# Four-layer graph network, last pair of the attention layer: masks first, sums and one division on VectorE, end graph by graph

**Trace summary.** How to read it: one execution, slowest core, us unless ns; L and a number is a source line. 1 busy time by engine, 2 the same in 40 slices (tenths; PEclk the granted TensorE clock), 3 DMA queues, 4 the chain that set the end, 5 groups by cost and what they waited for, 6 DMA issues and landing times.

```text
span 753.8 us, 22983 instructions
## 1 busy us (share of the span) xinstructions
PE 709.9 (94%) x6938; PEld 657.7 (87%) x6938; DVE 627.1 (83%) x2650; ACT 564.8 (75%) x1896; POOL 474.5 (63%) x610
## 2 busy tenths in 40 slices
PE   6999999998999999779998999999999999999995
PEld 5999999997777777679997899999999999999984
DVE  5888778776899999869998888888888888888863
ACT  3665655653778787747663899999999999999985
POOL 2445445445678778478884766667666766667652
PEclk9999999999999999879999999999999999999999
DMA  7323300000000000000000000000000000000001
GB/s 233 86 84 86 96 14 0 0 0 1 2 0 2 1 2 0 2 1 0 0 0 1 3 29 28 28 28 14 28 28 28 28 15 28 28 28 28 14 30 43
DMA packets 21682, 20.15 MB, mean 27 GB/s; under 512 B 2432, under 2 KB 21632, under 8 KB 21632
## 3 DMA queue, kind: packets, MB, share of 16 engines
q1 hardware_dynamic: 19440, 18.16, 7.6%
q10 hardware_dynamic: 2192, 1.44, 0.7%
HBM read 11.21 MB, written 8.39 MB: 26 GB/s over the span
## 4 chain that ended last, share of the span: by engine, by line
PE 76%; DVE 16%; issue 4%; ACT 1%; POOL 1%; DMA 1%; DVEq 0%; POOLq 0%; ACTq 0%
PE bank L253 43%; PE bank L1083 7%; PE bank L1075 5%; PE bank L1093 4%; PE bank L323 4%; PE bank L153 4%; PE bank L233 3%; PE bank L333 3%; DVE stats L116 3%; DVE xs L854 2%; DVE masked_e L830 2%; DVE leaky_e L835 2%; DVE att L848 2%; DVE small L838 2%; PE bank L243 1%
## 5 line engine op out<-in xcount | busy, mean ns | idle before, releaser
L1152 ACT ACTIVATE prob<-wide,small 128x128 f32<-128x128 f32 x512 | 199.0, 395 | 20.0 <-DVE small L1236 20.0
L1201 POOL TENSOR_TENSOR prob<-prob,small 128x512 f32<-128x512 f32 x128 | 133.3, 1041 | 104.3 <-DVE small L1250 104.3
L142 POOL TENSOR_TENSOR rstd<-vare,mhalf 128x2 f32<-128x2 f32 x128 | 88.8, 694 | 64.9 <-DVE vare L131 64.9
L1236 DVE CUSTOM_DVE_ANT_0 wide<-bank,mbias 128x128 f32<-128x128 f32 x512 | 116.0, 283 | 9.3 <-PE bank L1075 9.3
L224 POOL TENSOR_SCALAR xn<-xs,nmean,rstd 128x256 f32<-128x256 f32 x186 | 102.4, 561 | 12.8 <-POOL rstd L142 10.8
L116 DVE BATCH_NORM_STATS2 stats<-xs 128x6 f32<-128x256 f32 (+1 forms) x256 | 95.5, 415 | 5.8 <-DMA xs<-in_x_dram 4.7
L1152 ACT ACTIVATION_READ_ACCUMULATOR prob<-wide,small 128x1 f32 x512 | 98.4, 192 | 0.0
L1159 ACT COPY probT<-bank 128x512 f32<-128x512 f32 x128 | 72.1, 588 | 6.3 <-PE bank L1083 5.3
L1083 PE MATMUL bank<-ident,prob 128*128 128x128 f32 x512 | 73.9, 276 | 1.9 <-POOL prob L1201 1.9
L490 POOL TENSOR_TENSOR rnorm<-norm,mhalf 128x2 f32<-128x2 f32 x32 | 22.1, 691 | 79.9 <-ACT relsq L431 79.9
L1083 PEld LDWEIGHTS bank<-ident,prob 128*128 128x128 f32 x512 | 57.0, 140 | 8.9 <-issue 5.9
(11 more groups left out here) (136 smaller groups left out, 1795.9 us busy)
## 6 DMA issues: line engine op xcount, KB each, us to landing
out_dram<-xs SPq DMA_DIRECT2D x32, 256.0 KB, 2.1
xs<-in_x_dram SPq DMA_DIRECT2D x29, 256.0 KB, 2.7
xs<-in_x_dram ACTq DMA_DIRECT2D x1, 512.0 KB, 7.2
xs<-in_x_dram ACTq DMA_DIRECT2D x1, 256.0 KB, 4.0
wq<-in_L_gnn_Wq_dram SPq DMA_DIRECT2D x1, 256.0 KB, 3.6
wk<-in_L_gnn_Wk_dram ACTq DMA_DIRECT2D x1, 256.0 KB, 4.9
wv<-in_L_gnn_Wv_dram SPq DMA_DIRECT2D x1, 256.0 KB, 5.5
w<-in_L_gnn_W_dram SPq DMA_DIRECT2D x1, 256.0 KB, 7.3
```

Of the source, the lines that this page charges most:

```text
L142: nc.gpsimd.tensor_tensor(rstd[:, b, :], vare[:, b, :], mhalf[:, :], ALU.pow).then_inc(rstd_ready, 1)
L1152: ins = nc.scalar.activation(prob[:, r, i, :], wide[:, r, i, :], ACT.Exp, bias=nmax[r][:, i:i + 1], scale=-1.0, accum_out=rsum[r][:, i:i + 1])
L1201: nc.gpsimd.tensor_tensor(prob[:, r, :, :], prob[:, r, :, :], rinv[r].unsqueeze(2).to_broadcast([128, QUAD, N]), ALU.mult).then_inc(prob_r ...
L1236: nc.vector.tensor_tensor_reduce(out=wide[:, r, i, :], in0=SS[r][:, i * N:(i + 1) * N], in1=mbias[:, :], scale=-1.0, scalar=3e38, op0=ALU. ...
```

**Old kernel.**

- median of 3 runs: 755.95 us (754.49 to 757.42)
- the profiled execution: 755.72 us, its span 753.8 us
- busy share of the span: PE 94%, DVE 83%, ACT 75%, POOL 63%
- 735 to 740 us: PE, DVE, ACT, POOL busy: 3.91, 3.70, 4.86, 1.43 of 5 us
- 740 to 745 us: 2.97, 2.21, 4.48, 3.98 of 5 us
- 745 to 750 us: 2.90, 0.69, 1.17, 0.00 of 5 us

**Reference program.**

```python
def _L3_gnn_ref(x, adj, Wq, bq, Wk, bk, Wv, bv, Wo, bo):
    q = (x @ Wq + bq).reshape(b, n, H, HD)
    k = (x @ Wk + bk).reshape(b, n, H, HD)
    v = (x @ Wv + bv).reshape(b, n, H, HD)
    scores = jnp.einsum('bqhd,bkhd->bhqk', q, k) / jnp.sqrt(jnp.float32(HD))
    scores = scores + (1.0 - adj)[None, None, :, :] * -1000000000.0
    attn = jax.nn.softmax(scores, axis=-1)
    out = jnp.einsum('bhqk,bkhd->bqhd', attn, v).reshape(b, n, d)
    return out @ Wo + bo
...
h = jnp.maximum(_layernorm(x, axis=-1), 0.0)
x = x + _L3_gnn_ref(h, adj, ...)
```

**Modification.** Only the last pair (`LAST` = 31) and what is left of the two before it are ordered anew.

- VectorE masks all four units of the last pair in a row; ScalarE copies the transposes of pair 30 ahead of the last pair's exponentials.
- The row sums of units 2 and 3 come from a VectorE reduction over the exponentials; ScalarE reads no accumulator for these two.
- VectorE divides unit 3 and copies the transpose of unit 0.
- `project_o` of pairs 29 and 30 writes the bank `TQ`, free by then.
- The last pair is attended into two banks, a graph in each; the split, the projection, the update and the store run graph by graph.
- The bias is added to the last pair's x one period earlier.

```diff
--- before.py
+++ after.py
@@ -1042,6 +1042,12 @@
             def has(p, low, high=PAIRS):
                 return not isinstance(p, int) or low <= p < high
 
+            LAST = PAIRS - 1
+            last_pt_ready, half_done, half_high, half_low = sem("l3_last_pt_ready"), sem("l3_half_done"), sem("l3_half_high"), sem("l3_half_low")
+            half_y, sum_step = sem("l3_half_y"), sem("l3_sum_step")
+            last_prob_ready = sem("l3_last_prob_ready")
+            last_o, last_y = (SS[3], SS[2]), (SS[0], SS[1])
+
             @block.tensor
             def _(pe):
                 def turn(p, b):
@@ -1077,15 +1083,21 @@
                     ins.then_inc(s_done, 1)
 
                 def turn_prob(p, r):
-                    pe.wait_ge(prob_ready, R * p + r + 1)
-                    pe.wait_ge(pt_ready, since(R * p + r - 1))
+                    last = isinstance(p, int) and p == LAST
+                    if last and r == 3:
+                        pe.wait_ge(last_prob_ready, 1)
+                        pe.wait_ge(pt_ready, R * LAST + 1)
+                    else:
+                        pe.wait_ge(prob_ready, R * p + r + 1)
+                        if not last or r < 2:
+                            pe.wait_ge(pt_ready, since(R * p + r - 1))
                     for i in range(QUAD):
                         ins = nc.tensor.transpose(PT[r % 2][:, i * N:(i + 1) * N], prob[:, r, i, :], ident[:, :])
                     ins.then_inc(pt_done, 1)
 
                 def attend(p, b):
                     pe.wait_ge(pt_ready, R * p + R)
-                    pe.wait_ge(x_done, since(p))
+                    pe.wait_ge(x_done, p - 1 if isinstance(p, int) and p == LAST - 1 else since(p))
                     for g in range(2):
                         for c in range(C):
                             for r in range(R):
@@ -1095,25 +1107,44 @@
                                                        start=True, stop=True)
                     ins.then_inc(o_done, 1)
 
-                def project_o(p):
+                def attend_last():
+                    pe.wait_ge(pt_ready, R * LAST + 3)
+                    for g in range(2):
+                        for c in range(C):
+                            for r in range(R):
+                                h = c * R + r
+                                ins = nc.tensor.matmul(last_o[g][HD * r:HD * (r + 1), c * N:(c + 1) * N],
+                                                       valb[LAST % 2][:, g, HD * h:HD * (h + 1)], probT[:, r, g * C + c, :],
+                                                       start=True, stop=True)
+                        ins.then_inc(half_done, 1)
+
+                def project_last():
+                    for g in range(2):
+                        pe.wait_ge(half_low, g + 1)
+                        split_product(last_y[g][:, 0:D], lambda k, c: oTs[k][:, g, c, :],
+                                      lambda k, c: wo3[k][:, c, :]).then_inc(half_y, 1)
+
+                def project_o(p, ps=YY):
                     pe.wait_ge(o_ready, p + 1)
                     for g in range(2):
-                        ins = split_product(YY[:, g * D:(g + 1) * D], lambda k, c: oTs[k][:, g, c, :],
+                        ins = split_product(ps[:, g * D:(g + 1) * D], lambda k, c: oTs[k][:, g, c, :],
                                             lambda k, c: wo3[k][:, c, :])
                     ins.then_inc(y_done, 1)
 
                 def period(p, b):
                     if has(p, 0):
                         scores(p)
-                    if has(p, 2, PAIRS + 2):
+                    if has(p, 2, PAIRS - 1):
                         project_o(p - 2)
-                    if has(p, 1, PAIRS + 1):
+                    if has(p, 1, PAIRS):
                         turn_prob(p - 1, 2)
                         turn_prob(p - 1, 3)
+                    if isinstance(p, int) and p == LAST:
+                        project_o(LAST - 2, TQ)
                     if has(p, 0, PAIRS - 1):
                         project_q(p + 1)
                         project_k(p + 1)
-                    if has(p, 1, PAIRS + 1):
+                    if has(p, 1):
                         attend(p - 1, 1 - b)
                     if has(p, 0):
                         turn_prob(p, 0)
@@ -1135,8 +1166,15 @@
                 with pe.Fori(1, PAIRS // 2 - 1) as j:
                     period(2 * j, 0)
                     period(2 * j + 1, 1)
-                for p in range(PAIRS - 2, PAIRS + 2):
-                    period(p, p % 2)
+                period(LAST - 1, 0)
+                period(LAST, 1)
+                pe.wait_ge(x_done, LAST - 1)
+                project_o(LAST - 1, TQ)
+                pe.wait_ge(last_pt_ready, 1)
+                turn_prob(LAST, 2)
+                turn_prob(LAST, 3)
+                attend_last()
+                project_last()
 
             @block.scalar
             def _(act):
@@ -1152,6 +1190,19 @@
                         ins = nc.scalar.activation(prob[:, r, i, :], wide[:, r, i, :], ACT.Exp, bias=nmax[r][:, i:i + 1],
                                                    scale=-1.0, accum_out=rsum[r][:, i:i + 1])
                     ins.then_inc(exp_done, 1)
+
+                def exponentials_last(r):
+                    act.wait_ge(pt_done, R * LAST - R + r + 1)
+                    for i in range(QUAD):
+                        act.wait_ge(s_masked, QUAD * (R * LAST + r) + i + 1)
+                        ins = nc.scalar.activation(prob[:, r, i, :], wide[:, r, i, :], ACT.Exp, bias=nmax[r][:, i:i + 1],
+                                                   scale=-1.0)
+                    ins.then_inc(exp_done, 1)
+
+                def copy_o_last(g):
+                    act.wait_ge(half_done, g + 1)
+                    act.wait_ge(y_done, LAST)
+                    nc.scalar.copy(oTs[0][:, g, :, :].rearrange("p c n -> p (c n)"), last_o[g][:, 0:D]).then_inc(half_high, 1)
 
                 def copy_pT(p, r):
                     act.wait_ge(pt_done, R * p + r + 1)
@@ -1186,8 +1237,18 @@
                 period(0)
                 with act.Fori(1, PAIRS - 1) as p:
                     period(p)
-                period(PAIRS - 1)
-                period(PAIRS)
+                for r in range(1, R):
+                    copy_pT(LAST - 1, r)
+                exponentials(LAST, 0)
+                exponentials(LAST, 1)
+                copy_o(LAST - 1)
+                exponentials_last(2)
+                exponentials_last(3)
+                copy_pT(LAST, 1)
+                copy_pT(LAST, 2)
+                copy_pT(LAST, 3)
+                copy_o_last(0)
+                copy_o_last(1)
 
             @block.gpsimd
             def _(pool):
@@ -1201,17 +1262,21 @@
                     nc.gpsimd.tensor_tensor(prob[:, r, :, :], prob[:, r, :, :], rinv[r].unsqueeze(2).to_broadcast([128, QUAD, N]),
                                             ALU.mult).then_inc(prob_ready, 1)
 
-                for p in range(PAIRS + 1):
-                    if has(p, 1, PAIRS + 1):
+                for p in range(PAIRS):
+                    if has(p, 1):
                         divide(p - 1, 3)
                     if p + 2 < PAIRS:
                         inverse_root(pool, p + 2, stats_ready, rstd_ready, p % 2)
                         pool.wait_ge(tr_done, p + 1)
                         centre(pool, p + 2, p % 2, rstd_ready, xn_ready)
+                    if p == LAST - 1:
+                        add_bias(LAST)
                     if has(p, 0):
                         divide(p, 0)
                         divide(p, 1)
+                    if has(p, 0, LAST):
                         add_bias(p)
+                    if has(p, 0):
                         divide(p, 2)
 
             @block.vector
@@ -1260,11 +1325,56 @@
                                             oTs[0][:, :, :, :].rearrange("p g c n -> p (g c n)").bitcast(F32),
                                             ALU.subtract).then_inc(o_ready, 1)
 
-                def update(p):
+                def update(p, ps=YY):
                     dve.wait_ge(y_done, p + 1)
-                    dve.wait_ge(bias_done, p + 1)
-                    nc.vector.tensor_tensor(x_pair(p), YY[:, :].rearrange("p (g d) -> p g d", g=2), x_pair(p),
+                    dve.wait_ge(bias_done, p + 1 if p < LAST - 1 else PAIRS)
+                    nc.vector.tensor_tensor(x_pair(p), ps[:, :].rearrange("p (g d) -> p g d", g=2), x_pair(p),
                                             ALU.add).then_inc(x_done, 1)
+
+                def sum_inverse(r):
+                    dve.wait_ge(exp_done, R * LAST + r + 1)
+                    nc.vector.tensor_reduce(rsum[r], prob[:, r, :, :], AX_X, ALU.add).then_inc(sum_step, 1)
+                    dve.wait_ge(sum_step, r - 1)
+                    nc.vector.reciprocal(rinv[r], rsum[r]).then_inc(rinv_ready, 1)
+
+                def divide_last():
```

(47 more changed lines are left out.)

**Outcome.** New time over old: 0.9968, so close to no change.

| | median of the runs | profiled execution | its span |
|---|---|---|---|
| before | 755.37 us (19 runs) | 755.72 us | 753.8 us |
| changed | 753.11 us (19 runs, 751.84 to 754.82) | 752.75 us | 751.0 us |

The changed kernel takes 0.9968 of the time before, 95% interval 0.9959 to 0.9977: 0.32% or 2.4 us less (1.7 to 3.1 by the interval), small but outside the noise. The work of the profile is nearly the same: PE 709.1 us busy, DVE 630.8, ACT 563.3, POOL 472.8 (before: 709.9, 627.1, 564.8, 474.5).

The account below looks back on a forecast made before the run. In the last 20 us TensorE was taken to wait for ScalarE's exponentials, then a serial chain and the store. Gains of 0.85 + 1.6 + 0.1, about 2.6 us, take 755.95 to 753.3 us; range 751.3 to 755.4.

Parts of the forecast that it names:

- 0.85 us up to the last attend: Before the last attend: ScalarE gains 1.1 us, sum and division lose 0.2 to 0.3, so attend starts near 745.3, not 746.14.
- 1.6 us from there to the last update: From last attend to update, 4.9 us before: the halves overlap, with hand-overs about 3.3 us, gaining 1.6.
- 0.1 us at the store: At the end of the span, 2.75 us of store before: a store of half the size gains perhaps 0.1 us.
- the pipelining: Attend to update of the last pair: half operations and two projections of 0.84 us overlap, gaining 1.6 us.
- The hand-overs between the stages: From last attend to update: included by name in the total of about 3.3 us, without a size of their own.
- ScalarE's share: Last pair's exponentials: eight fewer accumulator reads (0.7 us) and one fewer copy (0.5) end them at 742.3, not 743.4.
- The step that failed: Before the last attend: it was to start near 745.3 us instead of 746.14, part of the 0.85 us gain.
- VectorE's part: After the exponentials: extra reduction costs 0.65 us, division goes from 1.04 us to about 0.7; 0.2 to 0.3 lost.
- The rival named in the forecast: Tail: VectorE's 2.8 us of moved work falls in line, halves cost some 1 us more: 759.8 us; slower given 0.05.

**Why the forecast was right in total and wrong in its parts.**

The forecast was 753.3 us, 2.6 less than before. Measured were 753.11 us and a ratio of 0.9968 (0.9959 to 0.9977), 2.4 us less. The total holds. Its three terms do not: 0.85 us up to the last attend came out as 0.1, 1.6 us from there to the last update as 1.18, 0.1 us at the store as 0.54. Together that is 1.8 us in the profiles and not 2.6, so the closeness of the total is in part luck: 1.8 and 2.6 both lie within the measured 1.7 to 3.1 us.

In this part the tail is the stretch from the start of the last pair's scores to the end of the span. Attend is the multiplication of the exponentials, divided and transposed, by the values, and a unit is 2 of the 8 heads for both graphs of a pair.

**Main cause of the gain: the last pair's end goes graph by graph.** With this part alone on the kernel before the ratio was 0.9966 (0.9953 to 0.9979); with this part alone undone in the changed kernel it was 1.0002 (0.9988 to 1.0016). Attend to the end of the last update fell from 4.91 to 3.73 us, because ScalarE's copy and VectorE's subtraction wait for half the columns (0.38 and 0.43 us) and run under TensorE's work for the other graph. From the update to the end of the span it fell from 2.75 to 2.21 us; the last transfer is 128 KB, with 1.7 us from issue to landing instead of 2.1 for 256 KB.

**Sizes within that term.** The forecast had 1.6 us for the pipelining and 0.1 for the store. Measured were 1.18 and 0.54. Half operations cost more than half: 0.38, 0.43 and 0.42 us where 0.35 each was put, and the first half of attend 0.69 where 0.55 was; that is 0.3 us. The hand-overs between the stages, 0.12 us in the chain, had been named but not added: the forecast's durations alone make its 3.3 us. The errors of the two sizes cancel by luck: 1.7 forecast, 1.72 measured.

**ScalarE's share: right.** Eight accumulator reads and one copy less were to bring the last exponential from 9.9 to 8.8 us after the last scores start. It ended at 8.8. The forecast left ScalarE's start where it was; it came 0.17 us later (1.80 us after the scores instead of 1.63), and its work from there to the last exponential, 6.99 us instead of 8.29, made up for that. What follows it cost 0.3 us more than before, as forecast: the last unit was divided 10.4 us after the scores instead of 11.25.

**The step that failed: that the last attend would start 0.85 us earlier, at 11.8 us after the scores instead of 12.63.** It started at 12.54, and at 12.87 in a second profile. The sum added VectorE's part to ScalarE's and let the last attend follow the last unit's division by the old distance. It took every TensorE duration from rows at full clock and didn't ask what the new order does to TensorE's idle time. The distance grew from 1.38 to 2.10 us instead. Copying pair 30's transposes first lets its attend start 3.6 us after the scores instead of 4.4. The last pair's first transposes slip from 5.6 to 6.0 us, since all masks and the exponentials stand ahead of their reciprocal. The wait between the two grows from 0.15 to 1.29 us, and another of 0.73 follows (0.98 before). TensorE was busy 0.98 of 3 us, and then the granted clock was half for a little over 3 us. In the kernel before the emptiest 3 us of this stretch had 1.27 busy, and the clock stayed 1.00. Unit 1's transposes took 1.12 us and the projection of pair 30 2.81, and the transposes of units 2 and 3 stood behind them until 743.3 us, though unit 2 was divided at 742.4. TensorE's rows for the two transposes and the projection, first in the kernel before, then in the changed one:

```profile
739.13 0.66 PE L1083 MATMUL bank<-ident,prob 128*128 128x128 f32 x4 [0.15 <-POOL prob L1201]
740.77 0.66 PE L1083 MATMUL bank<-ident,prob 128*128 128x128 f32 x4 [0.98 <-POOL prob L1201]
742.17 1.69 PE L253 MATMUL bank<-wo,oTs 128*128 128x256 f32 x12 [0.75 <-DVE oTs L1259]
...
738.49 0.66 PE L1095 MATMUL bank<-ident,prob 128*128 128x128 f32 x4 [1.29 <-POOL prob L1262]
739.88 1.12 PE L1095 MATMUL bank<-ident,prob 128*128 128x128 f32 x4 [0.73 <-POOL prob L1262]
740.64 2.81 PE L253 MATMUL bank<-wo,oTs 128*128 128x256 f32 x12
```

Fifteen useless transposes in those two waits show it: clock 1.00, projection 1.64 us, attend at 11.82 us, where the forecast had put it, tail 17.72 instead of 18.48 us, ratio 0.9955 (0.9939 to 0.9972). With the clock kept up, the parts ahead of the attend are worth 0.81 us beside the 0.85 forecast; a profile with ScalarE's sums and GpSimd's division put back, in which the clock stayed up too, puts 0.42 of it to the sums and the division. The times agree: in the runs at the highest mean clock, 0.993, the kernel with the fifteen transposes took 750.79 to 751.27 us and the one with only the end by graphs 751.88 to 752.39. As the change stands, these parts bring nothing that the medians show.

The Trainium skill, TensorE: Matmul & The Clock Gate, Part 1, says that the reduced clock is TensorE's default and that activity releases the full one, with two states, half and full. The trace agrees: windows at 1.00 and 0.50 and mixtures of both at the edges, and 0.50 behind the emptiest stretch, though one profile, told under Open, kept 1.00 behind the same stretch. The same page, under Terms, prices the loss at the throttled time multiplied by (1 - K/N), K/N being the share of clock pulses passed. By that, an estimate for this stretch, 3.4 us at half clock, is 1.7 us. The runs show less: the projection of pair 30 ended 10.9 us after the scores instead of 9.7 at full clock, and the fifteen transposes gave the kernel back 0.76 us, so the measurement decides. Part of the loss fell into waits that TensorE has at full clock too, as the 0.29 us for unit 2's division.

**The rival named in the forecast**, 759.8 us if VectorE's new work falls in line and half operations cost as much as whole ones, did not come: VectorE waited 0.48 us before the copy and had ended its division before TensorE could use it, and a half operation cost 0.38 to 0.43 us beside 0.59 to 0.69 for a whole one. That the wait moved to TensorE's clock was not in it.

**Open.** Which part of the new order alone triggers the fall was not tried; the wide gap between pair 30's attend and the last pair's first transposes is the likely one, argued from the profiles. That gap isn't enough by itself. With ScalarE's sums and GpSimd's division put back, TensorE had the same waits of 1.29 and 0.73 us and the same emptiest 3 us (0.98 busy), and its clock stayed 1.00:

```profile
739.94 0.66 PE L1095 MATMUL bank<-ident,prob 128*128 128x128 f32 x4 [1.29 <-POOL prob L1262]
741.32 0.66 PE L1095 MATMUL bank<-ident,prob 128*128 128x128 f32 x4 [0.73 <-POOL prob L1262]
742.07 1.65 PE L253 MATMUL bank<-wo,oTs 128*128 128x256 f32 x12
```

Of four profiles with these waits unfilled three show a fall, 7.3, 7.8 and 8.5 us after the scores. What decides between them stays open.

**What to carry to other kernels.**

Where a kernel drains at its end with one unit of work per engine, cut that unit in two and store each half when it is ready: here 1.7 us of a 20 us tail. After a reordering that lets an engine finish earlier and then wait, price its next stage at the clock that it will be granted and not at that of the rows before, and read the clock window by window. If the clock fell and there is idle time in front, a few matmuls into a free bank can pay for themselves: fifteen of them made this tail 0.76 us shorter.

**What was not expected of the hardware.**

- Two waits of 1.29 and 0.73 us with four transposes between them were followed by half clock for over 3 us in three profiles of four. The kernel before has waits of 0.73, 0.15, 0.98, 0.75, 0.51, 0.67 and 1.43 us in its tail and kept 1.00.
- The mean granted clock comes in steps that order the times of one and the same kernel: the kernel before took 753.36 to 754.07 us at 0.993 and 757.04 to 757.82 us at 0.986 in the 31 runs beside four of the other kernels. Most of the spread of 4 us in a kernel of 755 goes with these steps; that each step is one more fall fits the profiles (3.4 us at half clock lowers the mean over 750 us by 0.0023), but no run isolates it.
- An exponential of 128x128 without its accumulator read takes 0.29 us from start to start (eight in 2.45 us, the last of them 0.39), with it 0.39.
